# Attention scores of a unit's first two steps issued together, the third's behind six or seven filler matmuls

## What was changed

At the first step of a unit (k=0, but not the very first) TensorE now issues the scores of that step and of the next, then the masked values of the step before if any, then the step's fillers, then the scores of the third step. No scores of the next unit are issued in the last two steps of a unit. From k=1 on, scores run two steps ahead as before. MATMULS gives the first step of nearly every unit six or seven fillers, and fewer to the steps after it; the total per pair is unchanged.

```diff
-        MATMULS.append([4, 2, 2] + [6, 1, 1, 2, 2, 2, 2] + [4, 2, 2, 2, 3, 3, 2, 3, 3, 2, 3]
-                       + [3, 2, 2, 2, 2, 3, 2, 2, 2, 3, 2, 2, 3, 2, 3])          # pairs 0 to 3
+        MATMULS.append([6, 1, 1] + [7, 1, 1, 2, 2, 1, 2] + [6, 1, 2, 2, 2, 3, 2, 3, 3, 2, 3]
+                       + [6, 1, 1, 2, 2, 3, 2, 2, 2, 2, 2, 2, 3, 2, 3])
...
-        MATMULS.append([4, 2, 2] + [6, 1, 1, 3, 3, 2, 3] + [5, 3, 3, 3, 3, 4, 2, 3, 3, 2, 3]
-                       + [4, 2, 2, 2, 2, 3, 3, 2, 3, 3, 2, 2, 2, 2, 1])          # pair 4
+        MATMULS.append([6, 1, 1] + [7, 2, 1, 3, 2, 1, 3] + [7, 2, 3, 3, 3, 3, 2, 3, 3, 2, 3]
+                       + [6, 1, 1, 2, 2, 3, 3, 2, 3, 3, 2, 2, 2, 2, 1])
...
-        MATMULS.append([4, 2, 2] + [6, 2, 0, 0, 0, 0, 0] + [4, 1, 1, 2, 0, 2, 2, 2, 2, 2, 2]
-                       + [4, 1, 1, 2, 2, 2, 0, 2, 2, 2, 2, 2, 2, 2, 2])          # pairs 5 and 6
+        MATMULS.append([6, 1, 1] + [7, 1, 0, 0, 0, 0, 0] + [6, 0, 1, 1, 0, 2, 2, 2, 2, 2, 2]
+                       + [6, 0, 1, 1, 2, 1, 0, 2, 2, 2, 2, 2, 2, 2, 3])
...
-        MATMULS.append([4, 2, 2] + [4, 2, 2, 8, 8, 8, 8] + ...                   # pair 7
+        MATMULS.append([6, 1, 1] + [6, 1, 1, 8, 8, 8, 8] + ...
...
                 p, ic, k = STEPS[n]
-                if n + 2 < NS:
+                if k == 0 and n > 0:
+                    scores(n)
+                    scores(n + 1)
+                elif n + 2 < NS and k > 0 and STEPS[n + 2][2] > 1:
                     scores(n + 2)
...
                     masked_values(n - 1)
                 if k == 0:
                     filler(p, n - SP * p)
+                    scores(n + 2)
                 t.wait_ge(s_exp, n + 1)
                 open_values(n).then_inc(s_pv, 1)
                 if k != 0:
                     filler(p, n - SP * p)
```

More of the change, by code:

```diff
@@ L71 @@
         FILLERS.append(own + [("wo", i // 2, i % 2) for i in range(24)])
-        MATMULS.append([4, 2, 2] + [4, 2, 2, 8, 8, 8, 8] + [8, 8, 8, 8, 7, 7, 6, 6, 6, 7, 6]
+        MATMULS.append([6, 1, 1] + [6, 1, 1, 8, 8, 8, 8] + [8, 8, 8, 8, 7, 7, 6, 6, 6, 7, 6]
                        + [6, 6, 7, 6, 5, 5, 6, 5, 5, 6, 5, 5, 6, 5, 5])
```

## What the kernel has to compute

```python
x = x + attention(layernorm(x))      # q, k with rope; causal softmax(q k^T / 8) v; times Wo, plus bo
x = x + ffn(layernorm(x))            # xr, xk: mixes of a row and the row before it
# ffn: sigmoid(xr Wr^T) * (relu(xk Wk^T)**2 Wv^T)
```

## Where the time went without the edit

| | |
|---|---|
| time, median of 3 | 622.86 us |
| profiled execution: its own time / its span | 626.01 us / 624.0 us |
| spans of the 8 cores | 618.0 to 624.0 us, clock 0.995 to 1.000 |
| PE busy | 587.7 us (94%) |
| ACT busy | 405.4 us (65%) |
| DVE / POOL busy | 336.2 us (54%) / 165.9 us (27%) |
| attention steps | about 72 to 434 us |
| PE idle until an exponential released psS, whole span | L363 1.9 us (8 times), L358 0.9 us (3 times) |
| ACT idle until scores (L363) released it, 73 to 434 us | 45.6 us |

### One profiled run, no edit

One profiled execution on the slowest core, in us unless ns is written; L12 is line 12 of the kernel. 1 busy time (PEld: TensorE's weight loads), 2 busy tenths in 40 slices (PEclk: granted clock), 3 DMA queues, 4 the chain that ended last, 5 costly groups with the idle time before them and its releaser, 6 DMA issues.

```text
span 624.0 us, 14712 instructions; the slowest of 8 cores (618.0 to 624.0 us)
## 1 busy us (share of the span) xinstructions
PE 587.7 (94%) x4744; PEld 267.4 (43%) x4744; DVE 336.2 (54%) x645; ACT 405.4 (65%) x486; POOL 165.9 (27%) x292
## 2 busy tenths in 40 slices
PE   0799999999999999999999999999989999999997
PEld 0354444444444444444444444444434444444443
DVE  2467355445544544545455456578965944656206
ACT  2797688788788787787898973656028446451360
POOL 4000621321421312213314223181310802605200
PEclk9999999999999999999999999999998999999999
DMA  8964852141320321322525415971992501501103
GB/s 187 213 209 137 119 78 69 34 80 27 69 58 24 71 54 34 67 52 62 93 55 86 75 36 157 206 139 37 150 153 34 169 35 25 177 2 68 68 0 136
DMA packets 61560, 55.26 MB, mean 89 GB/s; under 512 B 39472, under 2 KB 49712, under 8 KB 61488
## 3 DMA queue, kind: packets, MB, share of 16 engines
q1 hardware_dynamic: 51840, 38.57, 22.7%
q0 software_dynamic: 9216, 14.68, 17.3%
q10 hardware_dynamic: 432, 1.08, 0.5%
HBM read 44.08 MB, written 8.39 MB: 84 GB/s over the span
## 4 chain that ended last, share of the span: by engine, by line
PE 83%; DMA 7%; issue 3%; DVE 3%; ACT 2%; SPq 1%; DVEq 0%; ACTq 0%; POOL 0%; POOLq 0%
PE psP L302 16%; PE psO L370 14%; PE psS L363 12%; PE psS L489 6%; PE psP L326 5%; PE psS L473 5%; PE psS L481 5%; PE psP L310 4%; PE psO L481 4%; DMA ax<-x 3%; PE psS L310 3%; DMA htb<-h2m 3%; PE psO L489 2%; PE psS L326 2%; PE psO L473 2%
## 5 line engine op out<-in xcount | busy, mean ns | idle before, releaser
L575 ACT ACTIVATE er<-psS 128x1024 bf16<-128x1024 f32 (+1 forms) x288 | 275.1, 976 | 76.2 <-PE psS L363 47.1
L899 POOL TENSOR_SCALAR_AFFINE_SELECT em<-er 128x256 bf16<-128x256 bf16 x128 | 54.4, 442 | 217.5 <-ACT er L575 202.5
L370 PE MATMUL psO<-vsb,er 128*128 128x65 bf16 x1920 | 107.0, 194 | 3.2 <-DVE aoi L702 3.1
L363 PE MATMUL psS<-qt,kt 64*128 64x512 bf16 (+2 forms) x576 | 99.9, 361 | 2.8 <-ACT er L575 1.9
L370 PEld LDWEIGHTS psO<-vsb,er 128*128 128x128 bf16 x1920 | 76.9, 97 | 51.0 <-issue 48.4
L643 DVE CAST qraw<-psP 128x512 bf16<-128x512 f32 x64 | 44.1, 690 | 75.5 <-PE psP L302 75.5
L302 PE MATMUL psP<-h1t,wq 128*128 128x512 bf16 x256 | 72.0, 379 | 0.0
L302 PE MATMUL psP<-h1t,wk 128*128 128x512 bf16 x256 | 71.7, 379 | 0.0
L363 PEld LDWEIGHTS psS<-qt,kt 64*128 64x128 bf16 x576 | 25.6, 93 | 91.8 <-issue 89.6
L929 POOL TENSOR_TENSOR ax<-ax,vtmp 128x512 f32<-128x512 f32 x24 | 40.2, 1706 | 86.5 <-DVE vtmp L839 86.5
L595 ACT ACTIVATE rsb<-psS 128x512 bf16<-128x512 f32 x24 | 14.0, 596 | 57.4 <-PE psS L473 53.5
(11 more groups left out here) (87 smaller groups left out, 711.4 us busy)
## 6 DMA issues: line engine op xcount, KB each, us to landing
ax<-x SPq DMA_DIRECT2D x16, 512.0 KB, 7.9
swp<-qraw SPq DMA_DIRECT2D x256, 32.0 KB, 1.9
out<-ax SPq DMA_DIRECT2D x16, 512.0 KB, 2.7
xri<-x SPq DMA_DIRECT2D x9, 512.0 KB, 4.9
wvsb<-wv POOLq DMA_DIRECT2D x16, 128.0 KB, 7.6
wk<-wk POOLq DMA_DIRECT2D x8, 256.0 KB, 4.5
wq<-wq POOLq DMA_DIRECT2D x8, 256.0 KB, 4.1
wosb<-wo POOLq DMA_DIRECT2D x8, 256.0 KB, 4.2
```

What stands on the lines that cost most here:

```text
L363: ins = t.matmul(psS[n % 2][:, 512 * h + c0:512 * h + c0 + 512 - r0], kt[p % 2][64 * h:64 * h + 64, 128 * J:128 * J + 128], qt[p % 2][64 * ...
L370: return t.matmul(psO[:, 512 * h + 65 * b:512 * h + 65 * b + 65], weights, vsb[:, 1040 * J + 130 * p + 64 * h:1040 * J + 130 * p + 64 * h ...
L575: a.activation(er[n % 4][:, :].rearrange("p (a b) -> p a b", a=2)[:, :, 0:w], psS[n % 2][:, :].rearrange("p (a b) -> p a b", a=2)[:, :, 0: ...
L899: g.affine_select(em[d][:, :].rearrange("p (a b) -> p a b", a=2), er[n % 4][:, :].rearrange("p (a b) -> p a b", a=2)[:, :, c0:c0 + 128], [ ...
```

## A guess before measuring

TensorE was taken to set the pace in the attention stage. The three-step units' 5 us loss, with the other units about zero after their saved round trips, was summed to about 4 us slower, 626.5 us; range 617.5 to 632.

## Measured

The kernel now needs 0.89% more time.

The kernel with the change takes 628.27 us (median of 4 runs, 627.56 to 630.52) against 622.74 us before (now 4 runs): 1.0089 times as long, 95% interval 1.0058 to 1.0119, or 5.5 us slower. The profile is of core 3, the slowest.

The account below looks back on a forecast made before the run.

Parts of the forecast that it names:

- The round trips: First two score steps of a unit put together: one round trip of about 0.2 us saved, 31 times, about 6 us.
- The wait at the fourth step's scores: Start of a unit: TensorE waits for the second exponential, about 0.35 us with six fillers, about 0.15 with seven.
- The three-step unit: No later scores to fill in, masks one after another: about 4.2 us against 3.54, 0.6 lost in each of eight, 5 us.
- The other units, "about zero": Units of 7 to 15 steps: the wait takes back most or all of the round trip; together they sum to about zero.
- a gain in the second unit: The two head pairs that ScalarE nearly bounds: unit two gains, leaving these pairs about even; no size given.

## Looking back

### Why the prediction had the direction and the size right, and the place wrong

The prediction was 626.5 us, about 4 us slower, with a range of 617.5 to 632; measured were 628.27 us, 5.5 us slower.

**The main cause.** Before the change, scores ran two steps ahead across unit boundaries, so TensorE had given ScalarE the next unit's first scores while it finished the old one. The change lets this lead run out at the end of each unit and builds it up again, and TensorE waits while that happens. To count this, take the distance from each matmul's start to the next one's start, and call delay what it has over the usual distance of the same two kinds of matmul in all runs here (above 20 ns; medians of the cores). In the attention stage TensorE's delays grew from 9.9 to 22.1 us. That is 12.2 us lost; 31 round trips saved, at the 0.21 us read below, give 6.5 back; the stage grew by 5.2. The delays moved like this:

| delays of TensorE in the attention stage, us | before | after |
|---|---|---|
| three-step units (masks, second exponential) | 0.2 | 7.1 |
| first open values of the seven-step units, behind the normalisation | 4.5 | 0.0 |
| last two steps of the seven-step units, at their scores and values | 1.7 | 5.0 |
| first three scores of the units of 11 and 15 steps | 1.9 | 0.3 |
| fourth step's scores of the units of 11 and 15 steps | 0.0 | 4.1 |
| everything else | 1.7 | 5.6 |

What the first row adds is paid by the second row and by the round trips saved there: with the change in the units of 3 and 7 steps alone the kernel took as long as before (0.9999 of it, 0.9988 to 1.0010). With the change in the units of 11 and 15 steps alone (and one filler moved so that no rotation was waited for) it was 4.3 us slower. The 1.2 us between this and the whole 5.5 are within the intervals and were not isolated; the delays too grow by about 1 us more with the whole change than in the two parts added up, at the end of the seven-step units of the first five pairs.

What the restart costs depends on the work that covers it. With eight fillers instead of six at the start of the longer units, or with the pair of scores issued ahead of the old unit's last values, pairs 0 to 4 took as long as before (0.3 and 0.4 us less), and the loss that was left stood in pairs 5 and 6 (3.4 and 2.7 us), which have few fillers and where TensorE had to wait for ScalarE before the change already.

**The round trips: right.** The prediction took 0.2 us for going from the full-height matmuls to the 64-row scores and back. In the trace of the change two score steps together hold TensorE 0.54 us, two apart 0.33 each and 0.09 for the second entry: 0.21 saved. Lost delays less added time, divided by the entries saved, give 0.22 to 0.24 us in the change and in each of five variants of it, so delays and round trips together account for the time of all six. The Trainium skill, "TensorEngine Tiling (Array Packing)", section "Key Properties", says that changing the tiling mode drains TensorE. Both traces fit that, with about 0.1 us on each side of the scores (0.31 us from a filler to the scores against 0.22 from filler to filler, and 0.32 from the scores to the values).

**The wait at the fourth step's scores: right, a little high.** It was put at 0.35 us with six fillers and 0.15 with seven. The start-to-start distances show 0.22 to 0.30 with six in pairs 0 to 4, and 0.07 or less with seven. With eight fillers in the longer units of these pairs it was nearly gone (0.2 us in all, where it was 2.6).

**The three-step unit: its own size right, its account wrong.** The prediction gave it 4.2 us where it had 3.54, and took 0.6 us lost in each of eight, 5 us, as the whole of the loss. It is 4.30 us in the trace, with 0.9 us of delays: 0.6 for the masks, 0.25 for the second exponential. What the prediction left out is what is paid back next door. Before, the following unit's first open values stood 0.5 us waiting for the normalisation; with seven fillers and the third scores between, this wait is gone. With the seven-step unit's own saved round trip the two units come out even, as the run with the change in these two alone shows.

**The other units, "about zero": this step failed.** With the change in the units of 11 and 15 steps alone the kernel lost 4.3 us. Part of that was in the prediction's own prices: a wait of 0.35 us for a round trip of 0.2 is 0.15 lost in each of some fourteen such units, 2 us in all, which it rounded to zero. The rest it did not look for, as it looked only at the start of a unit. It did not ask what TensorE does in the last two steps of a unit once the next unit's scores are taken out of them: there the seven-step units have 3.4 us more delay than before. Nor did it ask what happens later in a unit that starts late and has few fillers. Pairs 5 and 6, in which I expected a gain in the second unit, lost 1.2 and 1.5 us (38.8 to 40.0 and 38.7 to 40.1), half of the whole. At the end of their seven-step unit TensorE now waits 1.0 us for the last two exponentials, but that mostly replaces waits that were there before: around this boundary it is 1.5 us of delay per pair, where it was 1.3. What is new is that the units of 11 and 15 steps behind it wait again, at the fourth step's scores, for masks and at later steps: 1.7 us per pair, where it was 0.2. Issuing the pair of scores ahead of the old unit's last values did not help these two pairs (2.7 us lost both ways), which fits that the missing lead is the cause there and not the order of two instructions.

The two errors, 5 us too much in one place and 4 to 5 too little in another, cancelled. The total was near the mark for that reason, which is luck.

**The filler lists** are not the main cause: alone they cost 3.1 us, but 2.4 us of that is a wait for a rotation of the next pair's queries which the change as a whole does not have.

### What to carry to other kernels

When work is grouped to save a mode change, ask which engine loses its lead by it: a lead of two steps that is let run out must be waited for at the end and built up again at the start. Here the start alone cost 0.2 to 0.3 us where six fillers stood against it, and an end up to 1.0, against the 0.2 us saved. What it costs depends on the other work around each restart: five pairs of heads that had fillers to spare came out even with eight of them there, the two that had few lost all the same. Follow the engine over the whole period, the steps that lose work as well as those that gain it, and look for waits that go away beside those that come: a wait in the new kernel is a loss only as far as it was not there before. Test the parts by kind of unit: a total that fits can be two errors that cancel.

### What the runs showed that was not expected

A filler's place matters for who reads its result: moving one filler of a pair's last unit from its sixth step to its last made the scores of the next pair wait 1.5 us for a rotation, twice. In the kernel with the change in the units of 11 and 15 steps alone, moving it back brought the time from 630.40 to 626.39 us. And the list of waits understates such delays: it counts idle time from modelled ends of 0.19 us for a value matmul, while value matmuls start 0.03 us apart. The 0.25 us for the second exponential in the three-step unit is in no list; only the distance from start to start shows it.
